# Layer 0's S made once ahead of its loop and copied by DMAs; turns, weights and joins moved

### What is the reference?

```python
# layer 0: both ends of the first frequency axis
X_ft = jnp.fft.rfft2(Xc, s=(r, r), norm='ortho')
top = jnp.einsum('bixy,ioxy->boxy', X_ft[:, :, :modes, :modes], w0)
bot = jnp.einsum('bixy,ioxy->boxy', X_ft[:, :, r - modes:, :modes], w1)
...
return jax.nn.silu(Xo + X @ W_res + b_res)
# layer 1: x_ft = rfftn(x), 16 x 16 modes, einsum 'bxyi,xyio->bxyo'
return spectral + (x @ skip_kernel + skip_bias)
# both
x = x + _L0_conv_ref(_gn(x), ...)
x = x + _L1_conv_ref(_gn(x), ...)
```

### What was edited?

Layer 0 now makes `S` as layer 1 did: eight passes ahead of the loop, each with four quarters of the width side by side in the 128 rows of a bank. ScalarE writes the high part and VectorE the low part into a tile that isn't loaded yet; DMAs copy each quarter three times into `S`, one quarter ahead of the loop, three within it. The 33rd row is made apart and copied as well. The x tile that goes to the lent slot is loaded in the loop instead of in mixing. Eight turns of x for layer 1 move into layer 0's loop, and the order of layer 1's tiles changes, so that the tile that comes back from DRAM is second instead of last. Layer 1's mixing has seven parts ahead; two of its joins are interleaved and the last is split into two, ahead of the norm product. In the first pass the fifth tile gets a slot that nothing has used.

```diff
-FIRST_SLOT = (0, 1, 3, 4, 0, 1, 2, 3)
+FIRST_SLOT = (1, 2, 3, 4, 0, 1, 2, 3)
 COLUMNS0 = (4, 5, 6, 7, 3, 0, 1, 2)
 SLOT0 = tuple(st % SLOTS for st in range(MSTEPS))
-COLUMNS1 = (0, 1, 2, 3, 7, 5, 6, 4)
-SLOT1 = (5, 6, 0, 4, 3, 1, 2, 5)
+COLUMNS1 = (5, 4, 6, 7, 0, 1, 3, 2)
+SLOT1 = (1, None, 2, 3, 5, 6, 4, 0)
+BACK = SLOT1.index(None)
...
+        g16[layer, :96] = np.concatenate([gh[:32], gh[:32], gl[:32]], 0)
+        if len(rows_of) > 32:
+            g16[layer, 96:99] = np.concatenate([gh[32:], gh[32:], gl[32:]], 0)
...
-        S_OPS = [(0, w0, 64, o) for w0 in (0, 64) for o in range(0, C, 8)] + [(1, 0, 128, o) for o in range(0, C, 4)]
-        S_EARLY = 8
...
-        S_AT = {t: n for n, t in enumerate([*range(-S_EARLY, 0), *(4 + 13 * i // 12 for i in range(24))])}
-        S_NEEDED = {0: S_EARLY, 16: 2 * S_EARLY, HC: len(S_OPS)}
...
-        def s_product(bank, Q16, n, half):
-            _, w0, width, o0 = S_OPS[n]
-            K3 = 3 * Q16.shape[3]
-            for u in range(CH // width):
-                last = nc.tensor.matmul(bank[0:K3, width * u:width * u + width],
-                                        Q16[:, o0 + u].rearrange("p a k -> p (a k)"),
-                                        D16[:, P * half + w0:P * half + w0 + width], start=True, stop=True)
-            return last
...
+        def rows_high(Qf, Q16, g):
+            return nc.scalar.activation(sixteen(Q16[0:R2], g), sixteen(Qf, g), ACT.Copy, scale=tau[0:R2, 0:1])
+
+        def rows_low(Qf, Q16, g):
+            return nc.vector.scalar_tensor_tensor(out=sixteen(Q16[R2:2 * R2], g), in0=sixteen(Qf, g), scalar=tau[0:R2, 0:1],
+                                                  in1=sixteen(Q16[0:R2], g), op0=ALU.mult, op1=ALU.subtract)
+
+        def rows_third(Q16, g):
+            return nc.gpsimd.tensor_copy(sixteen(Q16[2 * R2:], g), sixteen(Q16[0:R2], g))
...
-            WS = (5, 6)[layer]
+            WS = (5, 7)[layer]
...
-                        if layer == 1 and b < TURNED_EARLY - 1:
-                            turn_tile(b).then_inc(turned_tiles, 1)
...
+                    def join_rows(ks, count):
+
+                        pe.wait_ge(out_v, (ks[-1] + count) // 2)
                         for a in range(4):
-                            last = nc.tensor.matmul(JOIN[k4][:, own], join[:, 0],
-                                                    Ob[:, a, k:k + count, :].rearrange("p k c -> p (k c)"),
-                                                    start=a == 0, stop=a == 3)
+                            for k in ks:
+                                k4, own = k // 4 * 4, slice(C * (k % 4), C * (k % 4 + count))
+                                last = nc.tensor.matmul(JOIN[k4][:, own], join[:, 0],
+                                                        Ob[:, a, k:k + count, :].rearrange("p k c -> p (k c)"),
+                                                        start=a == 0, stop=a == 3)
                         return last
...
+                        elif layer == 1 and b == 6:
+                            join_rows((0, 4), 4).then_inc(joined_rows, 1)
                     if layer == 0:
-                        join_rows(14, 2).then_inc(joined_rows, 1)
+                        join_rows((14,), 2).then_inc(joined_rows, 1)
                     else:
 
-                        join_rows(8, 4).then_inc(joined_rows, 1)
+                        join_rows((8,), 4).then_inc(joined_rows, 1)
+                        join_rows((12,), 2)
+                        join_rows((14,), 2).then_inc(joined_rows, 1)
                     pe.wait_ge(dv, at["norms"])
                     nc.tensor.matmul(Np, ones[:, :], norm[:, :], start=True, stop=True).then_inc(pe_s, 1)
-                    if layer == 1:
-                        join_rows(12, 4).then_inc(joined_rows, 1)
...
+                        sp.dma_start(G16[:, :], tab_g[1]).then_inc(tables1_in[1], 16)
+
+                        sp.wait_ge(w_in[(PARTS - 1) % WS], 16 * 2)
                         sp.wait_ge(prod, 4)
-                        for st in range(SLOTS, MSTEPS):
-                            w0 = MW * (st - SLOTS)
-                            sp.dma_start(x1_tile(st).rearrange("p b (w c) -> p b w c", c=C),
-                                         x1d[:, w0:w0 + MW, :].rearrange("(b p) w c -> p b w c", b=HB)).then_inc(x1_loaded, 16)
+                        sp.dma_start(x1_tile(BACK).rearrange("p b (w c) -> p b w c", c=C),
+                                     x1d.rearrange("(b p) w c -> p b w c", b=HB)).then_inc(x1_loaded, 16)
                     if layer == 0:
 
-                        for st in range(FIRST_SLOTS, SLOTS):
-                            sp.wait_ge(prod, WS + st - FIRST_SLOTS + 1)
-                            load_x(sp, st)
-                    sp.wait_ge(tables, 16)
+                        sp.wait_ge(prod, WS + 1)
+                        load_x(sp, FIRST_SLOTS)
...
+                SPREAD_AT = (2, 6, 10)
+                AHEAD1_AT = (38, 44, NCH, NCH + 1, NCH + 2, NCH + 3, None)
...
+                lent = tiles[:, SLOT0[SLOTS - 1]].rearrange("p b n -> p (b n)").bitcast(F16)
+                high16, low16 = (part.rearrange("p (w c) -> p w c", c=C) for part in parts_of(lent, 2, W // 4 * C))
+                row_high, row_low = (sb(name, [P, 2, C], F16) for name in ("row_high", "row_low"))
...
+                TURN_AT = (24, 25, 26, 32, 33, 34, 40, 41)
...
+                    def spread(a):
+
+                        half, quarter = 1 - a // 2, slice(W // 4 * C * (a % 2), W // 4 * C * (a % 2 + 1))
+                        for copy, rows in enumerate((high16, low16, high16)):
+                            sp.dma_start(at_half(half)[R2 * copy:R2 * copy + R2, quarter],
+                                         rows[R2 * a:R2 * a + R2].rearrange("p w c -> p (w c)")).then_inc(s_in[a], 16)
+
+                    def spread_row(half):
+
+                        for copy, rows in enumerate((row_high, row_low, row_high)):
+                            sp.dma_start(S16[3 * R2 + copy:3 * R2 + copy + 1, half], rows[:, 1 - half]).then_inc(row_in[half], 16)
...
+                        elif b == 6:
+
+                            sp.wait_ge(f_ready, misc.index(("w",)) + 1)
...
+                    todo += [(key, spread, a) for key, a in zip(SPREAD_AT, (3, 1, 0))]
+                    todo += [(SPREAD_AT[-1] + 2, spread_row, 1), (SPREAD_AT[-1] + 7, load, SLOTS - 1)]
+                    sp.wait_ge(sh_ready, PASSES)
+                    sp.wait_ge(s_done, PASSES)
+                    spread(2)
+                    sp.wait_ge(s_done, PASSES + 1)
+                    spread_row(0)
...
+                    for n in range(PASSES):
+                        pe.wait_ge(low, SB * n // 16 + 1)
+                        pe.wait_ge(third, SB * n // 16 + 1)
+                        for u in range(SB):
+                            for a in range(4):
+                                last = nc.tensor.matmul(S_BANKS[n][R2 * a:R2 * a + R2, W // 4 * u:W // 4 * u + W // 4],
+                                                        Q16[:, SB * n + u, 0:R2], D16[:, W // 4 * a:W // 4 * a + W // 4],
+                                                        start=u == 0, stop=u == SB - 1)
+                        last.then_inc(s_ready, 1)
+
+                    pe.wait_ge(s_done, AHEAD)
+                    for half in range(2):
+                        last = nc.tensor.matmul(ROW_SUMS[:, half], D16[:, P * half:P * half + P], Q16[:, :, R2], start=True, stop=True)
+                    last.then_inc(s_ready, 1)
+                    for ch in range(AHEAD - 1):
+                        skip_product(ch)
                     for t in STEPS:
 
-                        if t in SKIP_AT:
-                            skip_product(SKIP_AT.index(t))
                         if 0 <= t < NCH:
-                            if t in S_NEEDED:
-                                pe.wait_ge(s_done, S_NEEDED[t])
+                            if t % (SCH // 2) == 0:
+                                pe.wait_ge(s_in[COLUMNS0[t // SCH] // 2], 16 * 3)
+                                pe.wait_ge(row_in[t // HC], 16 * 3)
...
+                    for g in range(QG):
+                        rows_high(Qf, Q16, g).then_inc(high, 1)
+                    for n in range(PASSES):
+                        act.wait_ge(s_ready, n + 1)
+                        nc.scalar.activation(s_of(high16, n), s_sums(n), ACT.Copy).then_inc(sh_ready, 1)
+                    act.wait_ge(s_ready, PASSES + 1)
+                    nc.scalar.activation(row_high[:, :, :], ROW_SUMS, ACT.Copy).then_inc(sh_ready, 1)
...
+                    for g in range(QG):
+                        v.wait_ge(high, g + 1)
+                        rows_low(Qf, Q16, g).then_inc(low, 1)
+                    for n in range(PASSES):
+                        v.wait_ge(sh_ready, n + 1)
```

(131 more changed lines are left out.)

43 lines of the change are left out of this document (12 added, 31 removed).

### Where does the old version spend its time?

The page is one execution under the profiler, slowest core; times in us unless marked ns, Lnnn a source line. Parts: engine busy times, 40 slices in busy tenths (PEclk is TensorE's granted clock), DMA queues, the critical chain, the costliest instruction groups (busy, mean ns, idle before and its releaser), DMA issues. The chain is left out here.

```text
span 344.7 us, 8155 instructions; the slowest of 8 cores (333.9 to 344.7 us)
## 1 busy us (share of the span) xinstructions
PE 276.4 (80%) x3260; PEld 171.2 (50%) x3260; DVE 227.4 (66%) x761; ACT 166.0 (48%) x290; POOL 91.0 (26%) x95
## 2 busy tenths in 40 slices
PE   0566867781986679999999999987696787999991
PEld 0112511261443378988787877833343534545450
DVE  0068929974612374248789499989785965995941
ACT  1021412144223185678785655563454755676552
POOL 0000000001300011878678887890010300000000
PEclk9998989898799875999999999996899568888888
DMA  7997999999999993669796875367086144878777
GB/s 201 301 317 250 280 330 326 351 342 334 315 334 326 330 340 139 196 168 366 222 348 209 286 273 198 114 204 290 1 243 260 33 118 130 318 323 330 286 323 291
DMA packets 14522, 89.18 MB, mean 259 GB/s; under 512 B 1908, under 2 KB 2516, under 8 KB 6868
## 3 DMA queue, kind: packets, MB, share of 16 engines
q1 hardware_dynamic: 14484, 88.65, 75.9%
HBM read 68.20 MB, written 18.87 MB: 253 GB/s over the span
## 5 line engine op out<-in xcount | busy, mean ns | idle before, releaser
L1146 POOL TENSOR_TENSOR tiles<-tiles,act_out 128x512 f32<-128x512 f32 x64 | 80.4, 1272 | 25.0 <-ACT act_out L1107 24.5
L1034 PE MATMUL Rp<-Wskip,xts 128*128 128x128 f32 x512 | 71.9, 285 | 1.8 <-PEq L603 1.8
L1034 PEld LDWEIGHTS Rp<-Wskip,xts 128*128 128x128 f32 x512 | 69.3, 200 | 5.8 <-issue 1.9
L227 DVE BATCH_NORM_STATS2 bst<-tiles 128x6 f32<-128x64 f32 (+1 forms) x352 | 57.3, 245 | 7.2 <-POOL tiles L1146 7.2
L227 DVE BATCH_NORM_STATS2 rows<-tiles 128x6 f32<-128x256 f32 x128 | 42.3, 415 | 27.2 <-DMA tiles<-in_x 27.2
L180 PE MATMUL Yp<-tiles,tab 128*64 128x512 f32 x128 | 37.0, 731 | 24.6 <-DMA Rt<-in_tab_r 12.7
L1107 ACT ACTIVATE act_out<-Rp,itau 128x512 f32<-128x512 f32 x64 | 43.7, 685 | 20.8 <-PE Rp L1046 19.8
L1297 PE MATMUL Rp<-tiles,Wskip 32*64 32x512 f32 x448 | 36.1, 762 | 1.8 <-DVE S L1385 1.8
L180 PEld LDWEIGHTS Yp<-tiles,tab 128*64 128x64 f32 x128 | 10.3, 166 | 49.7 <-issue 19.5
L595 DVE STREAM_TRANSPOSE tiles<-tiles 128x512 f32<-128x512 f32 x56 | 34.6, 677 | 0.0
L464 ACT ACTIVATE xts<-Yp 128x512 f32<-128x512 f32 x16 | 9.6, 598 | 50.8 <-PE Yp L180 50.8
(11 more groups left out here) (170 smaller groups left out, 315.4 us busy)
## 6 DMA issues: line engine op xcount, KB each, us to landing
tiles<-in_x SPq DMA_DIRECT2D x11, 2048.0 KB, 18.9
xts<-in_xt SPq DMA_DIRECT2D x32, 512.0 KB, 5.1
tiles<-in_fw SPq DMA_DIRECT2D x4, 2048.0 KB, 18.4
out<-rows SPq DMA_DIRECT2D x8, 1024.0 KB, 5.6
out<-S_high SPq DMA_DIRECT2D x8, 1024.0 KB, 4.8
more_weights_ahead<-in_fw SPq DMA_DIRECT2D x3, 2048.0 KB, 32.8
S<-in_conv SPq DMA_DIRECT2D x6, 1024.0 KB, 7.0
xts<-in_fw SPq DMA_DIRECT2D x1, 2048.0 KB, 14.5
```

The source lines that it names most:

```text
L227: return nc.vector.bn_stats(bst[:, st, g, :], tiles.rearrange("p t b (w c) -> p (t b w) c", c=C)[:, :, 2 * g:2 * g + 2])
L1034: last = nc.tensor.matmul(Rp[ch % BR][:, P * i:P * i + P], xts[:, u % XT, P * wp:P * wp + P], Wskip[:, :], start=i == 0, stop=False)
L1146: nc.gpsimd.tensor_tensor(chunk(ch), chunk(ch), act_out[:, ch % AO, :], ALU.add).then_inc(x1_ready, 1)
```

### How long did it take before?

| what | value |
|---|---|
| median of 3 runs (347.33 to 348.48) | 347.47 us |
| profiled execution, its own time | 346.52 us |
| its span, slowest core (core 1) | 344.7 us |
| TensorE busy | 276.4 us, 80% |
| VectorE busy | 227.4 us, 66% |
| ScalarE busy | 166.0 us, 48% |
| GpSimd busy | 91.0 us, 26% |
| layer 0's pass: ScalarE starts on the rows | 121.56 us |
| layer 1's mixing begins | about 247 us |
| layer 1's pass: ScalarE starts on the rows | 265.88 us |
| GpSimd add of a chunk | 1272 ns x64 |
| TensorE busy, 140 to 220 us | 80.0 of 80 us, clock granted 1.00 |
| granted clock, 130 to 140 us and 265 to 345 us | 0.61 and 0.80 |
| DMA share, 0 to 118 us | 0.95 |

### Did it help?

Change in run time: +4.8%.

The changed kernel takes 363.66 us (median of 4 runs, 361.48 to 364.93) against 347.40 us (median of 4 runs): ratio 1.048, 95% interval 1.0435 to 1.0524. The profiled execution took 361.48 us and its slowest core (core 7) 359.7 us. The forecast was 340.2 us. Here and in the experiments a ratio leaves out the runs in which the cores of one die ran at a lower clock, and a median holds every run.

The account below looks back on a forecast made before the run. The prediction took TensorE to set the time in layer 0's loop, and the DMA rate in the first pass and layer 0's mixing. It summed -6 + 2.5 - 1.8 - 2 to about -7.3 us: 340.2 us, range 336.0 to 344.5.

Parts of the forecast that it names:

- TensorE sets the time in the loop, so taking the S products out frees nearly 6 us: Layer 0's loop: tiles with S products take 13.1 us, without 11.2; moving them out of about three tiles saves nearly 6 us.
- The slow side: Copies queue behind x and xt, first sum 8 us late, TensorE's clock lower into loop and layer 1: 350 us; slower: 0.05.
- The first sum comes 2 to 3 us later: Ahead of layer 0's loop: splits as in layer 1 end after 9.9 us, then 5 us for copies' issue and landing.
- 1.5 to 2 us from the first pass: First pass: new slots let the fifth tile's load start at once, so all that follows comes 1.5 to 2 us earlier.
- About 2 us from layer 1's mixing: Layer 1's mixing and start: 1.25 us wait gone, joins about 1 shorter, one 0.7 us turn gone, norm product gives back about 1.

### Why was the prediction wrong?

The main cause: making layer 0's S ahead of the loop and copying it by DMA, which delays the first sum and fills the DMA queue that also brings xt to the loop. With S made as before, its seventh x tile loaded in mixing as before, and the rest of the change kept, the kernel took 346.81 us, the same as before the change (ratio 0.9974, 0.9939 to 1.001); with the change whole it took 363.66 us. The loss has two parts, as means of the eight cores: 5.6 us from tau to the first sum (14.9 to 20.5) and 12.7 us in the loop (98.8 to 111.5), where TensorE came to wait 13.0 us for xt; before, one core of the eight waited 0.5 us. The other stages come to about 1 us together: on the same means layer 0's pass starts 1.0 us sooner, layer 1's mixing starts 0.6 us later behind the last add and takes 1.4 us less, and layer 1's pass takes 1.7 us more.

- **"TensorE sets the time in the loop, so taking the S products out frees nearly 6 us": wrong, and this is the step that failed.** The kernel before did keep TensorE busy in the loop (80.0 of 80 us, 140 to 220 us). The products did go, and chunks between waits run at 1.11 us where 1.33 to 1.48 us stood with a product in them. But the limit moved at once to the DMA queue, for which the forecast's sum had no term in the loop. A faster loop wants its 512 KB of xt per two chunks sooner, and the change put nine copies of a quarter, three of a row and a load of 2 MB into the queue just there. From 156 to 176 us the DMA share was 1.03 and TensorE was busy 11.5 of 20 us. I never summed the DMA side of the loop. The kernel before had a DMA share of 0.87 from 154 to 174 us: little room was left for a loop that asks for more.
- **How it reached TensorE.** An xt load is issued when its slot comes free, six chunks before TensorE needs it. At 98.8 us for 64 chunks that was about 9.3 us before (an estimate), and the longest landing of an xt load in the loop took 9.2 us, as the mean of the eight cores: just in time. In the changed kernel the longest took 19.5 us. The one before the wait of 5.96 us was issued at 155.87 us, behind copies of S and of the row and the 2 MB store, and landed 19.2 us later; the six chunks were through after 13.4 us.
- **What in the queue did it.** Taken out alone, the nine copies of quarters in the loop gave back 3.8 us of it, the load of the seventh tile 0.5 us, which is inside the noise, and the row's copies nothing. All three together gave 12.1 us (111.5 to 99.4), and the kernel 351.5 us. The longest landing shows the same: 17.7, 19.6 and 19.1 us with one of them out, 12.3 us with the nine copies and the load out and 11.9 us with all three. I read this so that in a full queue another late transfer takes the place of the one taken away; no run tries that by itself. Even with all three out, the loop is no shorter than before (99.4 and 98.8 us): 5.3 us of waits for xt are left, by the order of issues behind the 2 MB store and a 2 MB load that were always there, and they eat most of the 6 us that the S products had cost. That those two are what holds xt then wasn't tried by a run.
- **The clock.** A long wait is paid twice. After the wait of 5.96 us the granted clock stood at its lower level (0.51 from 176 to 180 us, that is 1.2 GHz) and a chunk took 2.13 us instead of 1.11 us. Behind the waits of 2.50 and 3.35 us it was at 0.64 and 0.62 over the next 4 us or so (160 to 164 and 196 to 200 us), behind the one of 1.17 us at 1.00 (186 to 190 us).
- **The slow side, given 5 in 100: in part.** The forecast had named a way to 350 us: copies queue behind x and xt, the first sum comes 8 us late, and the lower clock goes on into the loop and into layer 1. The first sum did come 5.6 us later than before, but the copies ahead of it found the queue nearly empty (DMA share 0.02 from 125 to 128 us). The larger part of the loss, the waits for xt inside the loop, was not in it. TensorE went into the loop at the lower clock before the change too (0.50 from 132 to 136 us before, 0.50 from 136 to 140 us after).
- **"The first sum comes 2 to 3 us later": mis-sized.** It was 6.8 us later on the slowest core, 5.6 us on the mean. The passes and splits took about what layer 1 had taken for its own (10.6 us to the row's split, the last one; the forecast had 9.9 us without it). The copies took 8.8 us from the first issue to the first sum, where 5 us were estimated. 3.0 us of that are the three copies of the 33rd row: without them the first sum came at 17.5 instead of 20.5 us. They hold SyncE for 3.2 us one after another (1.26, 1.30 and 0.59 us) and land last, for 48 KB in all.
- **The price of a copy.** While the first quarter was copied the engines moved 202 GB/s for a share of 1, against 405 GB/s for the x and xt loads. Every copy reads and writes 32 partitions only. The Trainium skill, SBUF — State Buffer, "Door 1: The DMA port swizzle", says that partitions 0 to 31 reach only 8 of the 16 ports and so about half of the rate. The trace agrees with half of the rate; no run here changes the number of partitions, so that this is the reason isn't shown. But even this price, 11.7 us of all engines for nine copies in the loop (2.36 MB at 202 GB/s), did not convert into loop time one for one: it gave 3.8 us when it alone was taken away.
- **"1.5 to 2 us from the first pass": the dip closed, the gain isn't shown.** The fourth slice went from 250 to 339 GB/s. The slowest cores of the two profiled executions reach layer 0's pass 4.4 us apart, but the means of eight cores only 1.0 us (116.6 and 115.6 us at tau), and in the six other kernels that have the new slots tau stood at 117.5 to 118.2 us, later than before. The executions differ by more than what is looked for.
- **"About 2 us from layer 1's mixing": right in kind.** The wait of 1.25 us for the eighth part is gone, the interleaved joins take 1.95 us instead of 2.86, and the stage is 1.5 us shorter (18.8 to 17.4). The norm product did come later behind the last joins' start (3.6 us instead of 2.0), and took part of it back. Layer 1's pass is unchanged on the two slowest cores (78.8 and 78.7 us), but as the mean of the eight it took 77.9 us for 76.1; why isn't shown.

### What carries over to other kernels?

When work is taken from the engine that limits a loop, sum the next limit over the same stretch before counting the gain, DMA time first: bytes per step at the new, faster step, large transfers queued ahead, and everything that the change itself adds to the queue. A transfer that stood in an idle stretch of the DMA engines was free there, and the same transfer in a full stretch isn't. Set the lead of a prefetch beside the longest landing in that stretch, not the median (here 9.3 us of lead, 9.2 us before and 19.5 us after). In this full queue single removals understated the cause (3.8, 0.5 and 0 us alone, 12.1 us together), so take out the suspects together as well, and compare stages by the mean of all cores, not by the slowest core of each run.

### What did the runs show of the hardware?

- A copy from 32 partitions to 32 others within the core's memory moved 202 GB/s for full engines, half of what loads over 128 partitions moved (405 GB/s).
- A 16 KB copy into a single partition took SyncE 0.56 to 1.30 us to issue, and 4.1 us to land at best, 19.6 us in the full queue.
- xt loads of 512 KB took 7.4 us to land in the median with the change, 5.1 us before.
- Removing 2 MB of load from the full stretch changed the loop by 0.5 us with the copies there (111.5 to 111.0) and by 3.8 us without them (107.7 to 103.9). The longest landing of an xt load stayed at 19.6 us in the first case and fell from 17.7 to 12.3 us in the second.
